# Column-tiled logits, top-8 instructions and spread VectorE operations in the routing, and GpSimd's expert part without marks

## The edit

The logits now hold the gate (8 columns) as the stationary operand and stream the tokens, with the four blocks of 32 tokens of a tile in four column tiles; VectorE turns the result by a 32x32 transpose, and finds the two best with `max` and `max_index` in place of two rounds of reduce, compare and mask. The positions need 5 products in place of 14. The weight of a choice comes from tanh of half the difference in place of exp and reciprocal. VectorE's routing, layer-norm and table operations, which stood in runs ahead of the scores' maximum, are placed in four gaps between the step's large operations (`between`). In the expert part GpSimd's loop over blocks is written out, the small operation ahead of each indirect DMA is gone, and the scatters come two in a block in place of three.

```diff
 def logits_products(nc, job_ps, x2t, gate_t):
-    for t in range(TG):
-        for k in range(KD):
-            last = nc.tensor.matmul(job_ps[:, t * E:(t + 1) * E], x2t[:, k, t * P:(t + 1) * P], gate_t[:, k, :],
-                                    start=(k == 0), stop=(k == KD - 1))
+    for k in range(KD):
+        for j in range(P // SQ):
+            last = nc.tensor.matmul(job_ps[j * SQ:j * SQ + E, 0:P].rearrange("e (t i) -> e t i", t=TG), gate_t[:, k, :],
+                                    x2t[:, k, :].rearrange("p (t q) -> p t q", t=TG)[:, :, j * SQ:(j + 1) * SQ],
+                                    start=(k == 0), stop=(k == KD - 1))
     return last

 def position_products(nc, job_ps, r, carry):
+    nc.tensor.matmul(job_ps[:, 0:TG * E], carry.before[:, :], r.mboth[:, :, :].rearrange("p t e -> p (t e)"), start=True, stop=False,
+                     skip_group_check=True)
+    for v in range(TG):
+        last = nc.tensor.matmul(job_ps[:, (v + 1) * E:(TG + 1) * E].rearrange("p (t e) -> p t e", e=E), carry.ones[:, :],
+                                r.mboth[:, v, :].unsqueeze(1).broadcast_to([P, TG - v, E]), start=False, stop=(v == TG - 1),
+                                skip_group_check=True)
+    return last
-    for t in range(TG):
-        o = job_ps[:, t * E:(t + 1) * E]
-        nc.tensor.matmul(o, carry.ones[:, :], carry.seen_h[:, :], start=True, stop=False)
-        for v in range(t):
-            nc.tensor.matmul(o, carry.ones[:, :], r.mboth[:, v, :], start=False, stop=False)
-        last = nc.tensor.matmul(o, carry.before[:, :], r.mboth[:, t, :], start=False, stop=True)
...
+def turn_logits(nc, dve, job_ps, r, s, g):
+    dve.wait_ge(s.lg_mm, g + 1)
+    nc.vector.transpose(r.lg[:, :, :].rearrange("p t e -> p (t e)"), job_ps[:, 0:TG * SQ]).then_inc(s.route_ops, 1)
+def best_logits(nc, dve, r, s, g):
+    dve.wait_ge(s.route_ops, g * ROUTE + 1)
+    for t in range(TG):
+        last = nc.vector.max(r.best[:, t, :], r.lg[:, t, 0:E])
+    last.then_inc(s.route_ops, 1)
+def best_experts(nc, dve, r, s, g):
+    dve.wait_ge(s.route_ops, g * ROUTE + 2)
+    for t in range(TG):
+        last = nc.vector.max_index(r.best_at[:, t, :], r.best[:, t, :], r.lg[:, t, 0:E])
+    last.then_inc(s.route_ops, 1)
...
+def record_weights(nc, dve, r, s, carry, g, rec):
+    dve.wait_ge(s.lean_done, g + 1)
+    nc.vector.tensor_scalar(rec[:, 0, :, D + 1], r.lean[:, :], carry.halves[:, 0:1], carry.halves[:, 0:1], ALU.mult, ALU.add)
+    nc.vector.tensor_scalar(rec[:, 1, :, D + 1], r.lean[:, :], carry.halves[:, 1:2], carry.halves[:, 0:1], ALU.mult, ALU.add)
...
-            nc.scalar.activation(route.edelta[:, :], route.delta[:, :], ACT.Exp).then_inc(routed.ed_done, 1)
+            nc.scalar.activation(route.lean[:, :], route.delta[:, :], ACT.Tanh, scale=0.5).then_inc(routed.lean_done, 1)
...
+        def between(g, k, p, gap):
+            if p == 2 and gap == 1 and has_next(g):
+                ln1_variance(g + 1)
+            if p == 4 and gap == 2 and has_next(g):
+                ln1_shift_of(g + 1)
+            if p == 7 and known(g, 1) and has_next(g):
+                if gap == 1:
+                    ln2_moments(g - 1)
+                if gap == 2:
+                    ln2_variance(g - 1)
+                if gap == 4:
+                    ln2_shift_of(g - 1)
...
+            if p == 3:
+                if gap == 1:
+                    turn_logits(nc, dve, job_ps, route, routed, g - 2)
+                if gap == 2:
+                    best_logits(nc, dve, route, routed, g - 2)
+                if gap == 3:
+                    best_experts(nc, dve, route, routed, g - 2)
+                if gap == 4:
+                    choice_masks(nc, dve, route, routed, carry, g - 2)
...
             if pairs_back >= 1:
                 score_max(n - 1, (p - 1) % NP)
+            between(g, k, p, 1)
+            if pairs_back >= 1:
                 score_sub(n - 1, (p - 1) % NP)
+            between(g, k, p, 2)
...
                 times_q(n - 5, (p - 5) % NP)
+            between(g, k, p, 3)
             for i in pieces(g, p):
                 expert_lo(g, i)
+            between(g, k, p, 4)
...
             pool.wait_ge(y_out, i + 1)
             after(pool, added, i * 16)
-            pool.wait_ge(mark_set, i + 1)
-            nc.gpsimd.tensor_tensor(wait_mark[:, 1:2], wait_mark[:, 0:1], wait_mark[:, 0:1], ALU.add).then_inc(mark_set, 1)
             pool.indirect_dma_start(out, bass.IndirectOffsetOnAxis(meta[:, r, 0:1].bitcast(U32), 0), y[:, r % 2, :], None,
                                     compute_op=ALU.add).then_inc(added, 16)
...
-            if i in (7, 8, 9):
+            if i in (7, 8, 9, 10):
...
-                for n in range(3 * (i - 7), min(3 * (i - 6), 2 * TG)):
+                for n in range(2 * (i - 7), 2 * (i - 6)):
                     scatter(rec[j], slot[j], n, records_in)
...
-        run(pool, step, routing, everything_there)
+        for i in range(NB):
+            step(i, i % RB)
+            if i < HEAD:
+                for j in range(2):
+                    routing(j, i - 1 - j * BEHIND)
+            if i == HEAD - 1:
+                everything_there()
```

More of the change, by code:

```diff
@@ L60 @@
 WN = 2 * KD * F
-ROUTE = 17
+ROUTE = 6
 LAST = 6
@@ L113, in build @@
                                   for i, s in enumerate("hl"))
-        carry.last_lg = [nc.alloc_sbuf_tensor_at(f"last_{n}", [P, TG, E], F32, offset=top + 3 * KD * P * 4 + i * TG * E * 4)
-                         for i, n in enumerate(("lg", "lg2", "cand", "pos"))]
+        late = top + 3 * KD * P * 4
+        carry.last_lg = [nc.alloc_sbuf_tensor_at("last_lg", [P, TG, SQ], F32, offset=late),
+                         nc.alloc_sbuf_tensor_at("last_best", [P, TG, 8], F32, offset=late + TG * SQ * 4),
+                         nc.alloc_sbuf_tensor_at("last_best_at", [P, TG, 8], U32, offset=late + TG * (SQ + 8) * 4),
+                         nc.alloc_sbuf_tensor_at("last_pos", [P, TG, E], F32, offset=late + TG * (SQ + 16) * 4)]
         carry.x_turned, carry.x_hi, carry.x_lo = (keep.enter_context(nc.semaphore(n)) for n in ("x_turned", "x_hi", "x_lo"))
@@ L162, in turn_rows @@
     return nc.vector.transpose(xt[:, :, :].rearrange("p k (b i) -> p b k i", i=SQ), rows[:, r].rearrange("p b (k j) -> p b k j", j=SQ))
-def over_e(a):
-    return a.unsqueeze(2).broadcast_to([P, TG, E])
 def routing_buffers(sb, logits=None):
     r = Named()
-    r.lg, r.lg2, r.cand, r.pos = logits or (sb(n, [P, TG, E], F32) for n in ("lg", "lg2", "cand", "pos"))
+    r.lg, r.best, r.best_at, r.pos = logits or (sb("lg", [P, TG, SQ], F32), sb("best", [P, TG, 8], F32), sb("best_at", [P, TG, 8], U32),
+                                                sb("pos", [P, TG, E], F32))
     r.mask = sb("mask", [P, 2, TG, E], F32)
     r.mboth = sb("mboth", [P, TG, E], F16)
-    r.mtiles = sb("mtiles", [P, E], F32)
-    r.top, r.choice = (sb(n, [P, 2, TG], F32) for n in ("top", "choice"))
-    r.delta, r.edelta, r.wsum, r.wfirst = (sb(n, [P, TG], F32) for n in ("delta", "edelta", "wsum", "wfirst"))
+    r.delta, r.lean = (sb(n, [P, TG], F32) for n in ("delta", "lean"))
     return r
@@ L234, in place @@
-def place(nc, dve, job_ps, r, s, carry, g, slot, rec):
-    done = g * ROUTE
-    dve.wait_ge(s.pos_mm, g + 1)
[L238 to L250, removed]
-    with nc.allow_low_precision(reason="one term of each sum is not zero: a row number, exact in float32"):
[L252 to L259, removed]
@@ new lines, in both_masks, with place_rows @@
+def both_masks(nc, dve, r, s, g):
+    dve.wait_ge(s.route_ops, g * ROUTE + 4)
+    nc.vector.tensor_tensor(r.mboth[:, :, :], r.mask[:, 0], r.mask[:, 1], ALU.add).then_inc(s.m_done, 1)
+def place_rows(nc, dve, job_ps, r, s, carry, g):
+    dve.wait_ge(s.pos_mm, g + 1)
+    after(dve, s.pos_read, g)
+    nc.vector.tensor_tensor(r.pos[:, :, :], job_ps[:, 0:TG * E].rearrange("p (t e) -> p t e", t=TG),
+                            carry.next_row[:, :].unsqueeze(1).broadcast_to([P, TG, E]), ALU.add).then_inc(s.route_ops, 1)
@@ new lines, in pick_rows @@
+def pick_rows(nc, dve, job_ps, r, s, carry, g):
+    dve.wait_ge(s.route_ops, g * ROUTE + 5)
+    nc.vector.tensor_tensor(carry.next_row[:, :], job_ps[:, TG * E:(TG + 1) * E], carry.next_row[:, :], ALU.add).then_inc(s.pos_read, 1)
+    nc.vector.tensor_tensor(r.mask[:, :, :, :], r.pos[:, :, :].unsqueeze(1).broadcast_to([P, 2, TG, E]), r.mask[:, :, :, :],
+                            ALU.mult).then_inc(s.route_ops, 1)
+def record_weights(nc, dve, r, s, carry, g, rec):
+    dve.wait_ge(s.lean_done, g + 1)
+    nc.vector.tensor_scalar(rec[:, 0, :, D + 1], r.lean[:, :], carry.halves[:, 0:1], carry.halves[:, 0:1], ALU.mult, ALU.add)
+    nc.vector.tensor_scalar(rec[:, 1, :, D + 1], r.lean[:, :], carry.halves[:, 1:2], carry.halves[:, 0:1], ALU.mult, ALU.add)
+    nc.vector.tensor_copy(rec[:, :, :, D].bitcast(U32), carry.tok_ids[:, :].unsqueeze(1).broadcast_to([P, 2, TG]))
@@ L260, in place, with row_numbers @@
```

(95 more changed lines are left out.)

104 lines of the change are left out of this document (28 added, 76 removed).

## What the kernel has to compute

```python
logits = jnp.einsum('td,ed->te', xt, gate_w)          # 4096 tokens, 8 experts
w_topk, sel = jax.lax.top_k(logits, K)                # K = 2
w_topk = jax.nn.softmax(w_topk, axis=-1)
combine = combine.at[jnp.arange(T)[:, None], sel].add(w_topk)
h = jax.nn.silu(jnp.einsum('td,edf->tef', xt, w1))
y = jnp.einsum('tef,efd->ted', h, w2)
out = jnp.einsum('ted,te->td', y, combine)
x = x + jnp.tanh(g_ffn[0]) * out.reshape(x.shape)
```

## Where the time went without the edit

| | before |
|---|---|
| median of 3 runs | 782.55 us (781.37 to 789.14) |
| the profiled execution's span | 779.1 us |
| TensorE busy, weight loads busy | 740.5 us (95%), 618.1 us (79%) |
| VectorE busy | 609.3 us (78%) |
| ScalarE busy | 381.4 us (49%) |
| GpSimd busy | 422.0 us (54%) |

### Profiler output for the unedited kernel

One profiled execution on the slowest core, in us unless ns is written; L12 is line 12 of the kernel. 1 busy time (PEld: TensorE's weight loads), 2 busy tenths in 40 slices (PEclk: granted clock), 3 DMA queues, 4 the chain that ended last, 5 costly groups with the idle time before them and its releaser, 6 DMA issues. The chain is left out here.

```text
span 779.1 us, 23891 instructions
## 1 busy us (share of the span) xinstructions
PE 740.5 (95%) x8058; PEld 618.1 (79%) x8059; DVE 609.3 (78%) x1310; ACT 381.4 (49%) x675; POOL 422.0 (54%) x379
## 2 busy tenths in 40 slices
PE   7999999999999999988999998999999999999991
PEld 6577777777777677756898987899999999999991
DVE  5788889898999989796777778677767777777750
ACT  3686766766676766644435342233333333333330
POOL 5145445667576767554434848445555555555542
PEclk9999999999999999999999999999999999999996
DMA  7451534535262817233878874433333333333321
GB/s 295 148 175 71 183 116 150 196 116 193 111 226 75 272 48 242 85 109 117 237 205 218 238 189 91 66 51 50 48 50 50 49 50 48 51 51 50 50 29 21
DMA packets 93178, 93.89 MB, mean 121 GB/s; under 512 B 59312, under 2 KB 77936, under 8 KB 92720
## 3 DMA queue, kind: packets, MB, share of 16 engines
q1 hardware_dynamic: 31184, 64.97, 24.9%
q0 software_dynamic: 13392, 18.03, 13.4%
q10 hardware_dynamic: 48528, 9.92, 7.1%
HBM read 53.89 MB, written 37.95 MB: 118 GB/s over the span
## 5 line engine op out<-in xcount | busy, mean ns | idle before, releaser
L1427 PE MATMUL h_ps<-bx_h,w_now 128*128 128x128 f16 x2272 | 194.0, 219 | 6.5 <-DVE bx_l L1564 6.2
L1440 PE MATMUL pair_ps<-weights,ht_h 128*128 x1136 | 190.6, 273 | 2.0 <-DVE ht_l L1578 1.9
L1427 PEld LDWEIGHTS h_ps<-bx_h,w_now 128*128 128x128 f16 x2272 | 152.2, 98 | 10.9 <-DVE bx_l L1564 8.8
L1681 POOL DMA_INDIRECT out<-y,meta x71 | 148.5, 2092 | 16.0 <-issue 8.5
L1427 PE MATMUL h_ps<-bx_l,w_now 128*128 128x128 f16 x1136 | 156.3, 219 | 0.0
L1440 PE MATMUL pair_ps<-weights,ht_l 128*128 x568 | 154.9, 273 | 0.0
L1680 POOL TENSOR_TENSOR wait_mark<-wait_mark 128x1 f32<-128x1 f32 x71 | 37.6, 529 | 159.0 <-DMA out<-y,meta 102.1
L1440 PEld LDWEIGHTS pair_ps<-weights,ht_h 128*128 128x128 f16 x1136 | 109.9, 97 | 17.3 <-issue 2.7
L1251 POOL TENSOR_TENSOR r_l<-r,r_h 128x512 f16<-128x512 f32 x62 | 72.3, 1166 | 94.8 <-ACT r_h L828 93.5
L1505 ACT ACTIVATE y<-pair_ps,meta 128x256 f32<-128x256 f32 x71 | 33.7, 474 | 171.4 <-DVE meta L1559 75.2
L1576 DVE CAST ht_h<-hid 128x1024 f16<-128x1024 f32 x71 | 49.5, 697 | 73.3 <-ACT hid L1498 73.3
(11 more groups left out here) (274 smaller groups left out, 1336.9 us busy)
## 6 DMA issues: line engine op xcount, KB each, us to landing
stage<-in_w SPq DMA_DIRECT2D x16, 1024.0 KB, 8.7
w_split<-split SPq DMA_DIRECT2D x14, 1024.0 KB, 5.9
weights<-w_split SPq DMA_DIRECT2D x14, 1024.0 KB
rows<-records ACTq DMA_DIRECT2D x268, 32.0 KB
xin<-in_x SPq DMA_DIRECT2D x7, 512.0 KB, 5.4
x_even<-in_x SPq DMA_DIRECT2D x4, 512.0 KB, 3.6
x_odd<-in_x SPq DMA_DIRECT2D x4, 512.0 KB, 3.5
out<-x_even SPq DMA_DIRECT2D x4, 512.0 KB, 2.7
```

Source lines behind the costliest of these rows:

```text
L1427: last = nc.tensor.matmul(h_ps[r % 2][:, c, :], w1_now[:, r % 2, s, k * F + c * P:k * F + c * P + P], xt[:, r % 2, k, :], start=(j == 0 an ...
L1440: last = nc.tensor.matmul(y_ps[r % 2], ht[:, r % 2, c, :], weights_at(e, s, WN // 2 + c * D, D).rearrange("p o n -> p (o n)"), start=(c == ...
L1681: pool.indirect_dma_start(out, bass.IndirectOffsetOnAxis(meta[:, r, 0:1].bitcast(U32), 0), y[:, r % 2, :], None, compute_op=ALU.add).then_ ...
```

## Measured

Faster: a run takes 2.6% less time than it did.

The changed kernel takes 762.28 us (median of 4 runs, 760.86 to 762.91), against 782.86 us of the kernel before beside it. The ratio is 0.9737 with a 95% interval of 0.9695 to 0.9778, so about 20.6 us went. The profiled execution took 762.03 us, and its span is 760.3 us.

What follows compares the result with a forecast made beforehand. The prediction took TensorE to bound the kernel where the change acts. It summed 10.5 us from the attention, 3.5 from groups routed among expert blocks and 0.6 from the last mark to 14.6 us, so about 768 us, range 762 to 776.

Steps and rivals of the forecast that it cites:

- last term: End of the kernel: only GpSimd's last mark counts, 0.18 us and the 0.46 us behind it, 0.6 us saved.
- the first two: Attention, 10.5 us saved over six groups; two groups routed among expert blocks, 3.5 us saved.
- The logits: Routed group: sixteen passes of half the length in overlapping column tiles take about 0.6 us, not 1.85; saving near 1.25 us.
- The forecast's other case: Logits: column tiles run one after another, and about 776 us are left.
- A whole group: Each of six routed groups: 1.25 us from logits, 0.2 from position products, 0.3 from waits; about 1.75 us saved.
- The attention as a whole: Attention: about 1.75 us saved in each of six groups, 10.5 us.
- The expert blocks: Two groups routed among expert blocks: 1.25 us each, perhaps 1 us of shorter VectorE delay; 3.5 us saved.
- GpSimd's marks: Expert blocks: marks lie beside a saturated TensorE, so only the last one counts, 0.6 us saved.
- The way to a slower kernel: Expert blocks: indirect DMA holds the wait, its cycle passing TensorE's by 0.35 us in 71 blocks; 25 us more, 793 us.

## Afterwards

### Why the prediction was right in its total, and where its steps missed

The kernel became 20.6 us faster (762.28 us, ratio 0.9737); the forecast was 768 us, 14.6 us faster, with 762 as the lower bound. The direction was right. The cause of the outcome is threefold: the column-tiled logits (putting the old logits back into the changed kernel cost 1.0%, 769.35 us), GpSimd's half (the marks, small operations ahead of each add, left out, its loop written out, the scatters two in a block and the last three waits on SyncE; alone it made the kernel before 1.0% faster, 775.09 us), and what is left of the attention's and routing's half, about 0.6%, which no run isolated. The profiled executions, 18.8 us apart, place the gain: 8.56 us in the attention (forecast 10.5), 3.45 in the expert blocks (forecast 3.5) and 6.79 behind the last block's hidden layer (forecast 0.6). So the sum was short mainly by its last term, and that the first two came near is in good part luck, as the steps show.

**The logits: right.** The forecast took TensorE as the limit of the attention and 1.25 of the 1.85 us that the logits take in a group as saved, because small tiles of the array overlap. The trace after has 0.62 us, and the step with the logits (a group has eight steps) is 1.05 us shorter. The Trainium skill, "TensorE: Matmul & The Clock Gate", section "Why this matters for your kernels", states that matmuls with few output rows run at the same time if each writes its own 32 PSUM partitions; the trace agrees: 16 passes of 128 columns in 0.62 us, where 8 undivided ones took 1.05. The forecast's other case, that the column tiles run one after another and 776 us are left, doesn't follow from these rows: 16 undivided passes would take about 2.1 us by them, more than the old logits, and the forecast's own sum would then give about 780 us.

**A whole group: missed.** The forecast was 1.75 us for each of six routed groups. A steady group lost 0.72 us (42.29 to 41.57). The saving did come, 1.05 us from the logits, 0.23 from the position products and 0.44 from the vanished wait on the scores' subtraction; but 1.0 us was given back at once, because the bank that TensorE's next transposes need is now released by VectorE's update of `next_row`, in the third gap of its step, where before the reading of the positions ahead of the scores' maximum released it; TensorE waited 0.80 us for it. The forecast had called VectorE's operations no limit and had not asked what each of them releases. With that update put early in the changed kernel, the group fell to 41.00 us, though the time of the whole kernel (763.16 us) showed no gain.

**The attention as a whole: near by luck, through a second miss.** Forecast 10.5 us, measured 8.56 up to the first block's hidden layer, since one step of the last group, which the forecast did not look at, went from 8.30 to 4.63 us. There, before, the chain that builds the block table held VectorE, TensorE waited 0.81 and 1.97 us, and its granted clock was 0.70 of full speed in the mean from 339.5 to 345 us. In the changed kernel, with the table's operations spread over the gaps, it is 1.00 from 326 to 346 us, where the same steps lie.

**The expert blocks: 3.5 us forecast, 3.45 measured, by luck in the sum.** The forecast put 2.5 us of it on the logits of the last two groups, which are routed among the blocks, and 1 us on shorter delays by VectorE. The logits came nearly as forecast: from their start to the position products TensorE took 12.31 and 12.30 us before, 11.17 twice after, and 12.30 twice with the old logits back, so 2.3 us for both groups. But 2.5 us more went between the first group's position products and the second group's transposes (13.26 us before, 10.72 after, 10.73 with the old logits back), and some was given back elsewhere, so that the blocks as a whole took 386.33 us before, 382.88 after and 383.11 with the old logits. What gave that second part was not isolated. A candidate is ScalarE: the trace before has four table loads of 1.28 us around the two exponentials among the blocks, two of them in this stretch, and the trace after has none there, with tanh in place of the exponentials.

**GpSimd's marks: the step that failed.** The forecast said that they lie beside a saturated TensorE, so that only the last one counts, 0.6 us. Measured from the last block's hidden layer on, the kernel became 6.8 us shorter: 4.4 us up to the issue of the last add, and 2.4 us behind it. GpSimd was not free beside TensorE: its adds form a chain, each waiting for the one before, and in the kernel before they followed each other at 5.27 us in the mean of blocks 30 to 60, where a block took 5.32. So every add from block 30 on was issued 2.5 to 4.9 us after its result was there. The chain kept step with VectorE: in every block from 24 to 63 the add ended 0.08 to 0.24 us behind a VectorE copy of weights, of which there is one in a block, while with the marks gone it ended 1.43 us or more behind. In these blocks TensorE is the limit and the lag costs nothing; it is paid at the end. With the loop written out and the marks gone, all else as before, late adds followed each other at 4.55 to 4.77 us, the lag came down to 0.3 us, and the kernel was 0.5% faster (779.68 us, with 8.24 us in place of 12.05 from the last block's hidden layer to the last add). With the loop written out alone the lag stayed over 3 us and no gain can be shown (783.14 us). The 2.4 us behind the last add come from the last three waits, moved from GpSimd to SyncE: with them back on GpSimd in the changed kernel, the span ended 10.33 us behind the issue of the last add and not 7.76. GpSimd's busy share, 63 of 120 us, had hidden the lag. The idle time ahead of the marks showed it: of its 159.0 us, 102.1 are put down to the DMA of GpSimd's own last add, and only 2.5 to ScalarE's result.

**The way to a slower kernel**, as forecast, an indirect DMA that without the mark holds the wait itself and makes the chain longer, did not come: in the steady blocks GpSimd's adds took mostly 1.8 to 2.0 us after and 2.60 at most, against 1.56 to 3.11 before.

One thing stays open. In the changed kernel, marks put back, with or without the loop, cost 0.4 and 0.6% by the ratios (765.97 and 768.99 us, with intervals that overlap the changed kernel's) but brought the lag in the steady blocks only to about 1 us. So the marks go with a backlog of over 3 us only in the older surroundings. The cadence of the scatters alone doesn't explain that: in the one trace of the kernel before with two scatters in a block, the lag was down to 0.91 us behind the last scatter and back at 5.04 two blocks on, while in the changed kernel with marks it was 1.62 at most from block 19 on. (That run with two scatters in a block was 0.6% faster all the same, 779.61 us, and no trace shows where.) What in the older surroundings lets the lag grow again is not settled, nor whether the marks are needed to keep a backlog up or only to let it grow so far.

### What to carry to other kernels

In a loop with one saturated engine, take each chain that hands on results and measure its lag, producer's end to consumer's start, in the last trips: a chain whose own cycle is as long as a trip doesn't work a backlog off, and what is left of it in the last trip is paid at the end. When small operations are spread into gaps, list for each what it releases, and keep those that free a bank or a buffer for the limiting engine at the front. Waits that only guard the end can stand on an engine that has nothing else to do.

### What the runs showed of the hardware that was not expected

GpSimd's indirect add takes 1.55 us at the least in these traces, and 2.58 or 3.10 us in rows where VectorE's copy of weights begins behind the add's issue (1.8 to 2.0 us in the changed kernel, where the copy ends soon behind the issue). In the trace before (VectorE's timeline):

```profile
590.24 1.18 DVE L1570 COPY w_now<-weights 128x4096 f16 x1
...
595.76 1.38 DVE L1570 COPY w_now<-weights 128x4096 f16 x1
```

The adds issued at 588.96 and 594.12 end at 591.54 and 597.22, 0.12 and 0.08 us behind the end of these copies (591.42 and 597.14). The Trainium skill, "SBUF — State Buffer", section "A bandwidth-pool intuition that's wrong (but worth ruling out)", states that GpSimd can't write a DMA's descriptors while VectorE's copy holds the port that both share, and goes on about 115 ns behind its end; the trace agrees. The traces show more of it. In the kernel before, the add ends 0.08 to 0.24 us behind the end of a copy of weights in every block from 24 to 63, and so it does in the two other traces whose lag stayed over 3 us in these blocks (the loop alone written out, and the scatters alone changed). In the traces whose lag is about 0.3 or 1 us it ends 1.42 us or more behind. So the lagging chain keeps step with VectorE's copies, one in a block, which would explain why its cycle is no shorter than a block; no run took the copies away to show it. What brings a chain into that step, the marks or the length of the lag, no run isolated.
